# Cross attention of a decoder layer: the order of transpositions, similarities and values within a pair's period

### What is the reference?

```python
w1, w2, w3 = (w_sim[:d], w_sim[d:2 * d], w_sim[2 * d:])
Sim = (encoder_hc @ w1)[:, :, None] + (decoder_hq @ w2)[:, None, :] + jnp.einsum('bid,bjd->bij', encoder_hc * w3, decoder_hq) + b_sim[0]
A = jax.nn.softmax(Sim, axis=2)
hq_hat = jnp.einsum('bij,bjd->bid', A, decoder_hq)
Batt = jax.nn.softmax(jnp.max(Sim, axis=2), axis=1)
hc_bar = jnp.einsum('bi,bid->bd', Batt, encoder_hc)[:, None, :]
hc_hat = jnp.broadcast_to(hc_bar, encoder_hc.shape)
feats = jnp.concatenate([encoder_hc, hq_hat, encoder_hc * hq_hat, encoder_hc * hc_hat], axis=-1)
hcq = feats @ W_qv + b_qv
```

### What does the change do?

In a pair's period TensorE now does all transpositions first (six groups of the context of pair p + 2, three of the exponentials of pair p, one of the normed rows of pair p + 2, one of the result of pair p - 1), then the three groups of similarities of pair p + 1, then the three groups of values of pair p. The programs of the other engines are ordered to go with it: ScalarE takes the three exponentials of pair p + 1 together at the end of its period and keeps the values of pair p - 1 at its beginning, VectorE takes the three maxima together, the rows are normed three pairs ahead and turned two pairs ahead. The loops over pairs are written out for all 16 pairs. The work itself is the same.

```diff
@@ TensorE @@
-            def turn_x(p, u):
+            def turn_x(p):
                 pe.wait_ge(b_xn, p + 1)
-                if not before(p, 2):
-                    pe.wait_ge(b_hqT, p - 1)
-                elif p == 1:
-                    pe.wait_ge(b_xnT, 1)
-                pe.transpose(psO, xn[:, u], ident[:, :]).then_inc(b_x_turned, 1)
+                if p >= 3:
+                    pe.wait_ge(b_hqT, p - 2)
+                elif p >= 1:
+                    pe.wait_ge(b_xnT, p)
+                pe.transpose(psO, xn[:, p % 2], ident[:, :]).then_inc(b_x_turned, 1)
...
-            def values(p, k, g):
+            def values(p, g):
+                k = p % CR
+                if g == 0:
+                    if p + 2 < PAIRS:
+                        pe.wait_ge(b_xnT, p + 3)
+                    else:
+                        pe.wait_ge(b_hqT, p)
...
-                turn_exp(p, 0)
-                if not before(p, 1):
+                next_ctx(0, 1)
+                turn_exp(p, 0)
+                turn_exp(p, 1)
+                if p >= 1:
                     turn_hq(p - 1)
-                next_ctx(0)
-                if not after(p, 1, PAIRS):
-                    turn_x(p + 1, 1 - u)
-                turn_exp(p, 1)
-                next_ctx(1)
-
-                if after(p, 1, PAIRS):
-                    pe.wait_ge(b_hqT, p)
-                else:
-                    pe.wait_ge(b_xnT, p + 2)
-                values(p, k, 0)
-                next_similarities(0)
-                turn_exp(p, 2)
-                next_ctx(2)
-                next_similarities(1)
-                values(p, k, 1)
-                next_ctx(3)
-                next_similarities(2)
-                next_ctx(4)
-                values(p, k, 2)
-                next_ctx(5)
+                next_ctx(2, 3)
+                turn_exp(p, 2)
+                if p + 2 < PAIRS:
+                    turn_x(p + 2)
+                next_ctx(4, 5)
+                if p + 1 < PAIRS:
+                    for g in range(NG):
+                        similarities(p + 1, g)
+                for g in range(NG):
+                    values(p, g)
...
+            for p in range(PAIRS):
+                cross(p)
             turn_hq(PAIRS - 1)
@@ ScalarE @@
+            def cross(p):
+                if p >= 1:
+                    kept_hq(p - 1)
+                if p + 2 < PAIRS:
+                    turned_ctx(p + 2, p % 2, 0)
+                turned_exp(p)
+                if p >= 1:
+                    hq_turned(p - 1)
+                if p + 2 < PAIRS:
+                    turned_ctx(p + 2, p % 2, 2)
+                    turned_x(p + 2)
+                    turned_ctx(p + 2, p % 2, 4)
+                if p + 1 < PAIRS:
+                    for g in range(NG):
+                        exponentials(p + 1, g)
@@ VectorE @@
+            def cross(p):
+                if p + 2 < PAIRS:
+                    turned_ctx(p + 2, p % 2, 1)
+                turned_exp(p, 0)
+                if p + 2 < PAIRS:
+                    turned_ctx(p + 2, p % 2, 3)
+                turned_exp(p, 2)
+                if p + 2 < PAIRS:
+                    turned_ctx(p + 2, p % 2, 5)
+                    similarity_weights(p + 2)
+                inverse_sum(p)
+                if p + 1 < PAIRS:
+                    for g in range(NG):
+                        maxima(p + 1, g)
+                    row_maxima(p + 1)
+                if p + 3 < PAIRS:
+                    norm1(p + 3)
+                    row_term(p + 3)
```

More of the change, by code:

```diff
@@ L567, in products, with keep_rows, row_max @@
                 pool.tensor_tensor(x3[:, p], xnT[:, p], hqT[:, p], ALU.mult).then_inc(h_x3, 1)
-            def cross(p, k):
+            def keep_rows(p):
                 pool.wait_ge(b_xn, p + 1)
-                pool.tensor_copy(rows[:, p], xn[:, k % 2]).then_inc(b_rows_kept, 1)
+                pool.tensor_copy(rows[:, p], xn[:, p % 2]).then_inc(b_rows_kept, 1)
+            def row_max(p):
+                u = p % 2
                 pool.wait_ge(b_neg_max, p + 1)
                 pool.wait_ge(b_row_term, p + 1)
-                pool.tensor_tensor(rm_all[:, bass.ds(p, 1)], rs[:, k % 2], nm[:, k % 2], ALU.subtract).then_inc(b_row_max, 1)
-                if not before(p, 1):
+                pool.tensor_tensor(rm_all[:, p:p + 1], rs[:, u], nm[:, u], ALU.subtract).then_inc(b_row_max, 1)
+            pool.wait_ge(a_kv, PAIRS)
+            keep_rows(0)
+            keep_rows(1)
+            row_max(0)
+            keep_rows(2)
+            for p in range(PAIRS):
+                if p + 1 < PAIRS:
+                    row_max(p + 1)
+                if p + 3 < PAIRS:
+                    keep_rows(p + 3)
+                if p >= 1:
                     products(p - 1)
-            pool.wait_ge(a_kv, PAIRS)
-            tiles(pool, PAIRS, CR, cross)
             products(PAIRS - 1)
@@ L745, in hq_turned, with exponentials @@
                 act.activation(hqT[:, p], psO, ACT.Copy).then_inc(b_hqT, 1)
-            def exponentials(p, u, g):
+            def exponentials(p, g):
+                u = p % 2
                 if g == 0:
                     act.wait_ge(b_neg_max, p + 1)
-                    if not before(p, 2):
+                    if p >= 2:
                         act.wait_ge(b_sum, p - 1)
-                if not before(p, 1):
+                if p >= 1:
                     act.wait_ge(b_exp_turned, NG * (p - 1) + g + 1)
@@ L755, in exponentials, with kept_hq, turned_exp @@
                                accum_out=s3[:, u, g:g + 1]).then_inc(b_exp, 1)
[L757 to L763, removed]
-                if not after(p, 1, PAIRS):
-                    turned_x(p + 1)
-                exponentials(p, u, 2)
+            def kept_hq(p):
+                act.wait_ge(b_values, p + 1)
+                act.wait_ge(b_inv_sum, p + 1)
+                if p >= 1:
+                    act.wait_ge(b_hq_turned, p)
+                act.activation(hq[:, :], psO, ACT.Copy, scale=rz[:, p % 2]).then_inc(b_hq, 1)
+            def turned_exp(p):
                 act.wait_ge(b_exp_turned, NG * p + 2)
-                if not before(p, 1):
+                if p >= 1:
                     act.wait_ge(b_values, p)
@@ L793, in _ @@
             turned_ctx(1, 1, 2)
+            turned_x(1)
             turned_ctx(1, 1, 4)
[L795 to L802, removed]
+            for g in range(NG):
+                exponentials(0, g)
+            for p in range(PAIRS):
+                cross(p)
+            kept_hq(PAIRS - 1)
             hq_turned(PAIRS - 1)
@@ L1049, in turn_hq, with similarities @@
                 pe.transpose(psO, hq[:, :], ident[:, :]).then_inc(b_hq_turned, 1)
-            def similarities(p, u, g):
+            def similarities(p, g):
+                u = p % 2
                 if g == 0:
@@ L1061, in similarities, with next_ctx @@
                 last.then_inc(b_sim, 1)
[L1063 to L1073, removed]
+            def cross(p):
+                def next_ctx(*groups):
+                    if p + 2 < PAIRS:
+                        for g in groups:
+                            turn_ctx(p + 2, (p + 2) % CR, g)
+                next_ctx(0, 1)
                 turn_exp(p, 0)
-                if not before(p, 1):
+                turn_exp(p, 1)
+                if p >= 1:
                     turn_hq(p - 1)
-                next_ctx(0)
-                if not after(p, 1, PAIRS):
-                    turn_x(p + 1, 1 - u)
-                turn_exp(p, 1)
-                next_ctx(1)
-                if after(p, 1, PAIRS):
-                    pe.wait_ge(b_hqT, p)
-                else:
-                    pe.wait_ge(b_xnT, p + 2)
-                values(p, k, 0)
-                next_similarities(0)
-                turn_exp(p, 2)
-                next_ctx(2)
-                next_similarities(1)
-                values(p, k, 1)
-                next_ctx(3)
-                next_similarities(2)
-                next_ctx(4)
-                values(p, k, 2)
-                next_ctx(5)
+                next_ctx(2, 3)
+                turn_exp(p, 2)
+                if p + 2 < PAIRS:
[6 more added lines that the diff above has]
+                    values(p, g)
             tiles(pe, PAIRS, 2, attention)
@@ L1120, in _ @@
             pe.wait_ge(a_squared, PAIRS)
-            turn_x(0, 0)
-            for g in range(NG):
[L1123 to L1132, removed]
+            turn_x(0)
+            for g in range(2, 4):
+                turn_ctx(1, 1, g)
+            turn_x(1)
+            for g in range(4, 6):
+                turn_ctx(1, 1, g)
+            for g in range(NG):
+                similarities(0, g)
+            for p in range(PAIRS):
+                cross(p)
             turn_hq(PAIRS - 1)
@@ L1367, in inverse_deviations, with norm1, row_term @@
                 link(dve.reciprocal(rstd[:, first:end], rstd[:, first:end]))
-            def norm1(p, u):
-                if not before(p, 2):
```

(49 more changed lines are left out.)

### What did one profiled run look like?

The page is one execution under the profiler, slowest core; times in us unless marked ns, Lnnn a source line. Parts: engine busy times, 40 slices in busy tenths (PEclk is TensorE's granted clock), DMA queues, the critical chain, the costliest instruction groups (busy, mean ns, idle before and its releaser), DMA issues.

```text
span 491.1 us, 11194 instructions
## 1 busy us (share of the span) xinstructions
PE 408.6 (83%) x3227; PEld 300.3 (61%) x3228; DVE 310.0 (63%) x962; ACT 228.5 (47%) x590; POOL 175.4 (36%) x273
## 2 busy tenths in 40 slices
PE   5998999979999999999999898422799898997900
PEld 2564565647666666666766565321798787887800
DVE  2898599866665555555655347678367666666616
ACT  3554356555544444454543415533465555654604
POOL 5232222200100000001000031218489898999733
PEclk9999799999999999999999999555699999999975
DMA  5869012900565544445520240400122323223335
GB/s 140 196 158 220 15 28 82 364 4 6 154 160 156 154 130 126 125 125 147 164 68 1 60 114 0 171 6 0 28 34 34 38 39 39 35 37 38 31 92 155
DMA packets 35790, 45.09 MB, mean 92 GB/s; under 512 B 12000, under 2 KB 28896, under 8 KB 35632
## 3 DMA queue, kind: packets, MB, share of 16 engines
q1 hardware_dynamic: 29600, 40.44, 30.3%
q0 software_dynamic: 6160, 4.28, 6.9%
HBM read 38.74 MB, written 6.42 MB: 92 GB/s over the span
## 4 chain that ended last, share of the span: by engine, by line
PE 58%; DVE 9%; DMA 9%; issue 8%; POOL 5%; ACT 4%; DVEq 3%; SPq 3%; ACTq 1%; POOLq 0%
PE PS L1059 9%; PE PS L1041 9%; PE PS L1019 9%; PE PS L1031 5%; PE PS L994 5%; PE PS L1257 4%; DMA xg<-x_rows,gs 4%; DMA accumulated<-ys,ss 3%; PE PS L954 3%; PE PS L1144 2%; PE PS L985 2%; POOL turned L613 2%; DMA xT<-in_xT 2%; PE PS L965 2%; DVEq L397 2%
## 5 line engine op out<-in xcount | busy, mean ns | idle before, releaser
L1257 PE MATMUL PS<-xgT,arena 128*128 128x128 f32 x560 | 72.0, 284 | 0.0
L1257 PEld LDWEIGHTS PS<-xgT,arena 128*128 128x128 f32 x560 | 67.8, 198 | 2.0 <-issue 1.1
L741 ACT ACTIVATE turned<-PS 128x500 f32<-128x500 f32 x48 | 28.2, 587 | 86.6 <-PE PS L1019 85.2
L1019 PE MATMUL PS<-ident,arena 125*128 125x125 f32 x384 | 59.4, 277 | 1.6 <-DVE turned L1397 1.6
L650 POOL DMA_INDIRECT accumulated<-ys,ss x35 | 56.0, 1601 | 8.9 <-DVE gk L1710 2.7
L1019 PEld LDWEIGHTS PS<-ident,arena 125*128 125x128 f32 x384 | 42.2, 141 | 20.8 <-issue 18.3
L1041 PE MATMUL PS<-arena,mid 125*64 125x128 f32 x768 | 51.5, 277 | 0.0
L1397 DVE COPY turned<-PS 128x500 f32<-128x500 f32 x48 | 32.5, 676 | 29.6 <-PE PS L1019 29.6
L1041 PEld LDWEIGHTS PS<-arena,mid 125*64 125x64 f32 x768 | 42.5, 136 | 13.7 <-issue 13.2
L1059 PE MATMUL PS<-turned,xw 128*64 128x500 f32 x192 | 50.1, 599 | 0.8 <-DVE xw L1390 0.8
L1403 DVE TENSOR_REDUCE m<-PS 128x1 f32<-128x500 f32 x48 | 32.6, 679 | 28.0 <-PE PS L1059 28.0
(11 more groups left out here) (218 smaller groups left out, 694.4 us busy)
## 6 DMA issues: line engine op xcount, KB each, us to landing
arena<-in_ctx SPq DMA_DIRECT2D x32, 672.0 KB
w1s<-in_L_ffn_W SPq DMA_DIRECT2D x8, 512.0 KB, 7.2
arena<-in_ctx SPq DMA_DIRECT2D x32, 78.0 KB
arena<-in_L_ffn_W SPq DMA_DIRECT2D x8, 256.0 KB, 5.2
wide<-accumulated SPq DMA_DIRECT2D x8, 256.0 KB, 3.9
accumulated<-zero SPq DMA_DIRECT2D x1, 1024.0 KB, 13.0
x_rows<-xnT SPq DMA_DIRECT2D x1, 1024.0 KB, 5.6
accumulated<-xnT SPq DMA_DIRECT2D x1, 1024.0 KB, 7.3
```

The source lines that it names most:

```text
L1019: last = pe.transpose(psC[:, g % 2, c * JP:(c + 1) * JP], cx[0:JP, k, g // 3, (g % 3) * CG + c], ident[0:JP, 0:JP])
L1257: last = pe.matmul(PS[:, 1 + 2 * u + half, c * P:(c + 1) * P], w1t[:, u, half * F + c * P:half * F + (c + 1) * P], xgT[:, u], start=True, ...
```

### How fast was the old version?

| | |
|---|---|
| time, median of 3 runs | 493.06 us (492.52 to 493.15) |
| span of the profiled execution | 491.1 us |
| TensorE matmul, busy in the span | 408.6 us (83%) |
| TensorE weight load | 300.3 us (61%) |
| VectorE | 310.0 us (63%) |
| ScalarE | 228.5 us (47%) |
| GpSimd | 175.4 us (36%) |
| stretch 226.00 to 236.94 us: TensorE / VectorE / ScalarE busy | 10.82 / 6.47 / 4.94 us |
| granted TensorE clock in that stretch | 1.00 |

### What did the forecast say?

The prediction took TensorE to bound the kernel: context, values and similarities terms gave some 0.9 us a pair, counted as 0.55 to 0.6 us, over fourteen pairs about 8 us less. Forecast 485.0 us, range 481.0 to 490.5 us.

### Faster or slower?

Change in run time: -4.1%.

The changed kernel takes 472.60 us (median of 4 runs, 472.15 to 472.99) against 492.79 us before (4 runs, 491.20 to 493.15). The ratio is 0.9593, with a 95% interval of 0.9570 to 0.9616: about 20 us less, where 8 us less were forecast.

A forecast was written before the change was run, and what follows sets the result against it.

The forecast's parts named there:

- TensorE alone sets the pace there: Where the change acts, waits lie almost alone on TensorE; VectorE, ScalarE and loads are hidden, so only TensorE time counts.
- The terms of the sum: TensorE, each pair: context groups 0.45 us, values at most 0.28 us, similarities a like amount; some 0.9 us together.
- The term for similarities: Similarities on TensorE, at 0.99 us a group: assumed to gain about as much as values, at most 0.28 us a pair.
- The discount of that sum: Some 0.9 us a pair on TensorE counted as only 0.55 to 0.6 us, because parts overlap in the chain's hand-overs.
- the terms put at nothing: Written-out loops, said to cost nothing, and the last two pairs, said to lose no more than today; neither entered the sum.
- The written-out loops should cost nothing: Loops over pairs, written out by the change: claimed to cost nothing, with no gain counted.
- 0.7% of issue time: Share of issue time given beside the claim that the chain over two steady pairs lies almost alone on TensorE's instructions.
- The last two pairs should lose no more than today: End of the loop over pairs, where no context is left to turn: claimed to lose no more than before.
- The chain from similarities through maxima to exponentials: Last similarity to first weights' transposition: first exponential ready roughly 2 us later, hidden behind values (about 2.7 us) and two context transpositions.
- ScalarE's burst of exponentials and copies: ScalarE frees the two context banks late, TensorE waits 0.9 us in each pair: about 497 us; chance of slower 0.11.

### Why the prediction had the direction right and the size wrong

**The main cause.** In the old order TensorE changed eight times in each pair between matmuls with weights about 128 columns wide (all transpositions) and matmuls with weights 64 columns wide (similarities and values); in the new order it changes twice. Each change costs 0.15 us, on the average of the two directions. With the three groups of similarities put back between transpositions, and everything else of the change kept, the period rose from 9.58 to 10.48 us, 0.90 us for six more changes, and the kernel took 484.52 us; with one group put back it rose by 0.30 us, and the kernel took 477.34 us. Alternating similarities with values, both 64 wide, left the period at 9.58 us (473.74 us). With the context turned through 64-column weights the loss moved from the border of similarities and values to the borders inside the transpositions (values to context 2.62 us instead of 2.72 us); with the context turned by an ordinary multiplication at full width it stayed where it was (2.72 us).

Where the time went, by the starts of the same instructions in the two traces:

| stretch | before | after | difference |
|---|---|---|---|
| start to first transposition of rows (same work) | 104.18 us | 102.23 us | -1.95 us |
| to the first transposition of a result | 18.17 us | 19.46 us | +1.29 us |
| twelve periods, to the thirteenth | 131.15 us | 114.91 us | -16.24 us |
| last pairs, to the last transposition of a result | 24.94 us | 20.75 us | -4.19 us |
| to the end (same work) | 212.69 us | 213.81 us | +1.12 us |

Of the 16.24 us, the six changes account for 10.8 us: with the similarities put back those twelve periods took 125.72 us, against 114.91. The loops account for 1.9 us: the old order written out took 129.23 us, against 131.15. Some 3.5 us are left, 0.29 us in each period, and no run took them apart. The traces put about 0.18 us of it at the transposition of the rows: in the old order written out it starts about 0.62 us behind the group of context ahead of it (186.93 to 187.56 us in that trace), whereas a group alone needs 0.44 us. By the code it had to wait there until ScalarE had copied the result out of the PSUM bank that both go to, and in that trace the copy ends at 187.41 us; with the rows turned later in the period that wait is gone. The second and fourth lines belong together: the result is turned two groups of context and one of exponentials later in a period now, which lengthens the one and shortens the other, and the two are 2.90 us shorter in all. The first line is not the change's doing: in unchanged code, after TensorE had run nothing from 48 to 49 us, the granted clock stood at half, 1.2 of 2.4 GHz, to about 55.7 us in the one trace, and only to about 52.3 us in the other. The last line is the same work too, and no run shows why it took longer. Between the first transposition of rows and the last of a result, where both traces show a granted clock of 1.00, 2.4 GHz, the change gave 19.1 us.

**Point by point.**

- That TensorE alone sets the pace there, and only time on it counts: right. The chain of waits holds nothing else after the change either.
- The terms of the sum, about 0.9 us a pair at full count, read from a context group at 0.58 against 0.43 us and values at 1.02 against 0.88 us: right in size. Putting the similarities back, six changes, cost 0.90 us. The term for similarities was assumed, at up to 0.28 us; the chain of waits of the kernel before gives 0.15 us, as the line below shows.
- The discount of that sum to "0.55 to 0.6 us", because "the parts overlap in how the chain shares out each hand-over", which made the forecast about 8 us: this is the step that failed. The full 0.90 us was paid, because both sides of a hand-over were really dearer. The prices had been read as differences between rows of the same kind, so nothing was counted twice: three context groups at 0.15 us, two of values at 0.14 us and one of similarities at 0.15 us make 0.88 us. The prediction counted only the transpositions behind matmuls, four and then one, and not all changes, eight and then two, which would have given one price to multiply. The discount accounts for 4 to 5 of the 12 us by which the forecast fell short (0.30 to 0.35 us in fourteen pairs); the terms put at nothing, below, account for most of the rest.
- "The written-out loops should cost nothing": true, and incomplete. They gave 1.9 us, since the eight pairs of the loop took 10.85 to 11.09 us against 10.77 us in the others. Those starts could be read in the trace of before.
- The wait for that shared bank, ahead of the rows' transposition, was seen as 0.7% of issue time and not put into the sum; about 0.18 us a pair, by the traces.
- "The last two pairs should lose no more than today": they gained. The end took 20.75 us instead of 24.94 us, of which the later place of the result's transposition is some 1.3 us (an estimate, from two groups of context at 0.43 us and one of exponentials at 0.44 us).
- The chain from similarities through maxima to exponentials stays hidden: right in the steady periods, with 1.8 us to spare for the first exponential; at the head of the stage TensorE waited 0.8 us for one, once. ScalarE's burst of exponentials and copies, named as the strongest way to be slower, never came late for the context banks in the steady periods; TensorE waited for its copies twice, 1.6 us in all, both times at the head of the stage.

The line of that chain that shows a group of similarities behind values, 0.84 us, where one behind a transposition takes 0.99 us:

```profile
234.95 0.84 PE PS L1059 x4
```

Full count (0.9 us), the loop's 1.9 us and the wait, over fourteen pairs, make 0.9 x 14 + 1.9 + 0.18 x 14 = 17 us. That was within reach of the profile of the kernel before.

### What carries over to other kernels?

When TensorE is the limit, count how often in a period it changes between weights of full width and weights of half width, price one change from the trace (start to start, the same group behind its own kind and behind another), and multiply: here 0.15 us, six times a pair. Groups of the same width could be mixed here without a loss (four more changes between two 64-column kinds left the period at 9.58 us), so it is enough to sort by width. And compare the period inside a hardware loop with the same body written out at its head, where the trace has both.

### What did the runs show of the hardware?

- A change between weights 64 columns wide and 125 or 128 columns wide costs about 0.15 us in either direction (a context group 0.58 us behind similarities against 0.43 us behind a transposition, similarities 0.99 us behind a transposition against 0.84 us behind values), of which some 0.10 us stand at the hand-over itself (values to context 2.72 us against 2.62 us without the change of width). All 64-column work here goes to one half of the output's partitions or the other, and no run tells this split from the width. Between two shapes of equal width, or between transposition mode and ordinary multiplication, no such loss is seen (0.88 us for two groups of exponentials behind either).
- A run of context transpositions goes at 0.107 us each (eight in 0.86 us). The Trainium skill, page "TensorE: Matmul & The Clock Gate", section "LDWEIGHTS (loading the stationary operand)", gives a weight load's time as its columns divided by 1.2, in ns, which is 107 ns for 128 columns; the pace in this trace agrees, though the record of a single load lasts 0.14 us, so the transpositions seem to go at the pace of their weight loads.
- Why a change of width costs more than that pace is not settled. The timeline shows a gap in the weight loads there (0.17 us idle ahead of the context's first load behind the values), as if a load of the other width could not go ahead under the matmuls still running; no run here separates that from another reason. The gap goes with the width: with the context turned through 64-column weights it is gone there, and 0.17 us stand ahead of the exponentials behind the context and ahead of the context behind the result. The same page of the Trainium skill, section "The mechanism", says that a load is pulled ahead of running matmuls when its row group doesn't conflict with theirs or when it goes to the background weight buffer; no run here shows which of the two fails at a change of width, or whether either does.
- A hardware loop cost 0.1 to 0.3 us for each pair of 10.8 us on this path (10.85 to 11.09 us in the loop, 10.77 us written out). Its waits depend on its counter; whether that is what costs, no run shows.
